# A graph network's last dense pass: three elementwise products moved from GpSimd to VectorE

### What does this kernel compute?

```python
# per node row of 64; s1, o1, s2, o2: scale and offset of the two batch norms
h  = relu(layernorm(x))                 # (x - mean) * rsqrt(var + eps), clipped at 0
h2 = relu(agg1 * s1 + o1 + h)
y  = relu(agg2 * s2 + o2 + h2)
out = x + y
```

### What does the change do?

The three elementwise operations are issued by VectorE instead of GpSimd, with the same operands, semaphores and counts; the difference stands in `f_mean`, and the products come right behind it, ahead of the rest of VectorE's work on the block before.

```diff
@@ GpSimd
-            def f_center(m, b):
-                pool.wait_ge(S["f_mean"], m + 1)
-                if past(m, 2):
-                    pool.wait_ge(S["f_sum"], Q * (m - 1))
-                g.tensor_tensor(out=cols(l_xc[b][:]), in0=cols(l_x1[b][:]), in1=b8(f_stat[:, b, :]),
-                                op=ALU.subtract).then_inc(S["f_xc"], 1)
-
-            def f_scale(m, b):
-                for i, part in enumerate((l_a1, l_a2)):
-                    pool.wait_ge(S[f"f_agg{b}"], (m - b) * 16 + 32 + (32 if isinstance(m, int) and m == NB - 1 else 0))
-                    g.tensor_tensor(out=cols(part[b][:]), in0=cols(part[b][:]),
-                                    in1=bn_s[:, i, 0, :].unsqueeze(1).to_broadcast([128, BLK, D]),
-                                    op=ALU.mult).then_inc(S["f_p"], 1)
-
-            f_center(0, 0)
-            f_scale(0, 0)
-
-            def f_block(m, b):
-                if not isinstance(m, int) or m + 1 < NB:
-                    f_center(m + 1, 1 - b)
-                    f_scale(m + 1, 1 - b)
-
-            by_pairs(pool, NB, f_block, ahead=3)
@@ VectorE
             def f_mean(m, b):
...
+                dve.wait_ge(S["f_mean"], m + 1)
+                if past(m, 2):
+                    dve.wait_ge(S["f_sum"], Q * (m - 1))
+                v.tensor_tensor(out=cols(l_xc[b][:]), in0=cols(l_x1[b][:]), in1=b8(f_stat[:, b, :]),
+                                op=ALU.subtract).then_inc(S["f_xc"], 1)
+
+            def f_scale(m, b):
+                for i, part in enumerate((l_a1, l_a2)):
+                    dve.wait_ge(S[f"f_agg{b}"], (m - b) * 16 + 32 + (32 if isinstance(m, int) and m == NB - 1 else 0))
+                    v.tensor_tensor(out=cols(part[b][:]), in0=cols(part[b][:]),
+                                    in1=bn_s[:, i, 0, :].unsqueeze(1).to_broadcast([128, BLK, D]),
+                                    op=ALU.mult).then_inc(S["f_p"], 1)
@@
             f_mean(0, 0)
+            f_scale(0, 0)
             step.phase()
 
             def f_block(m, b):
                 step.begin(m)
                 if not isinstance(m, int) or m + 1 < NB:
                     f_mean(m + 1, 1 - b)
+                    f_scale(m + 1, 1 - b)
                 dve.wait_ge(S["f_sq"], m + 1)
                 v.tensor_reduce(out=f_stat[:, 2, :], in_=cols(l_sq[0][:]), axis=AX.X, op=ALU.add)\
                     .then_inc(S["f_ss"], 1)
```

### Where does the old version spend its time?

One profiled execution on the slowest core, in us unless ns is written; L12 is line 12 of the kernel. 1 busy time (PEld: TensorE's weight loads), 2 busy tenths in 40 slices (PEclk: granted clock), 3 DMA queues, 4 the chain that ended last, 5 costly groups with the idle time before them and its releaser, 6 DMA issues.

```text
span 5783.4 us, 54340 instructions
## 1 busy us (share of the span) xinstructions
PE 3053.1 (53%) x13700; PEld 2147.5 (37%) x13700; DVE 2889.9 (50%) x5953; ACT 1659.3 (29%) x3124; POOL 3727.1 (64%) x3287
## 2 busy tenths in 40 slices
PE   6863333433343888887444444436444444265556
PEld 4642222222222666665333333325333333242122
DVE  8964444444442666665444444423222222159998
ACT  4521111111112555554323323313222222122222
POOL 8877777777764333332888888845888888625554
PEclk8765555555556888898555555556555555577778
DMA  5521111111113333332111111123111111164443
GB/s 170 193 53 14 14 14 14 14 14 14 14 14 92 144 144 144 144 144 95 20 18 19 18 19 19 18 71 130 19 19 19 19 19 19 13 256 166 164 174 129
DMA packets 442855, 404.15 MB, mean 70 GB/s; under 512 B 388380, under 2 KB 388880, under 8 KB 408944
## 3 DMA queue, kind: packets, MB, share of 16 engines
q1 hardware_dynamic: 51528, 335.42, 15.4%
q0 software_dynamic: 390400, 67.21, 11.9%
q10 hardware_dynamic: 808, 0.17, 0.0%
HBM read 244.29 MB, written 155.27 MB: 69 GB/s over the span
## 4 chain that ended last, share of the span: by engine, by line
issue 24%; POOL 17%; PE 13%; DVE 9%; DMA 4%; ACT 1%; POOLq 0%; DVEq 0%; SPq 0%; ACTq 0%
POOL e_buf L466 11%; PE bank L1217 5%; POOL agg_tab L472 4%; DMA agg_tab<-v_buf,s_idx 3%; PE bank L1209 2%; DVE area L774 2%; DVE m_stat L767 2%; PE bank L1215 1%; PE bank L1362 1%; PE bank L1385 1%; PE bank L1387 1%; PE bank L1389 1%; DVE f_stat L629 1%; DVE f_stat L625 1%; DVE f_stat L628 1%
## 5 line engine op out<-in xcount | busy, mean ns | idle before, releaser
L1196 PE MATMUL bank<-ident,e_key 125*125 125x125 f32 x1600 | 434.7, 431 | 1538.1 <-DVE same L726 773.3
L487 POOL DMA_INDIRECT y_tab<-v_buf,to_i x400 | 794.6, 1987 | 366.4 <-issue 282.3
L1196 PEld LDWEIGHTS bank<-ident,e_key 125*125 125x125 f32 x1600 | 359.8, 318 | 1585.3 <-DVE same L726 801.7
L472 POOL DMA_INDIRECT agg_tab<-v_buf,s_idx x400 | 805.6, 2014 | 215.0 <-issue 133.3
L466 POOL DMA_INDIRECT e_buf<-agg_tab,g_idx x400 | 491.5, 1229 | 189.9 <-issue 121.0
L481 POOL DMA_INDIRECT area<-in_x,end_i x400 | 532.9, 1332 | 123.7 <-issue 121.6
L466 POOL DMA_INDIRECT e_buf<-x_tab,g_idx x400 | 498.7, 1247 | 132.6 <-issue 119.5
L767 DVE TENSOR_REDUCE m_stat<-area 128x8 f32<-128x512 f32 x400 | 272.0, 681 | 354.1 <-ACT area L1068 347.7
L519 POOL TENSOR_SCALAR m_stat<-m_stat 128x32 f32<-128x32 f32 (+1 forms) x400 | 92.9, 232 | 551.4 <-DVE m_stat L767 490.4
L1209 PE MATMUL bank<-ident,area 128*128 128x128 f32 x2000 | 322.5, 313 | 223.3 <-DVE area L774 219.5
L988 ACT ACTIVATE v_buf<-bank 125x128 f32<-125x128 f32 (+2 forms) x400 | 151.4, 380 | 873.4 <-DMA y_tab<-v_buf,to_i 793.7
(11 more groups left out here) (189 smaller groups left out, 7721.0 us busy)
## 6 DMA issues: line engine op xcount, KB each, us to landing
agg_tab<-wide SPq DMA_DIRECT2D x52, 992.0 KB, 12.1
area<-agg_tab SPq DMA_DIRECT2D x48, 1024.0 KB, 6.7
y_tab<-wide SPq DMA_DIRECT2D x24, 1024.0 KB, 4.5
area<-y_tab SPq DMA_DIRECT2D x24, 1024.0 KB, 5.0
area<-in_x SPq DMA_DIRECT2D x24, 1024.0 KB, 8.2
x_tab<-area SPq DMA_DIRECT2D x24, 1024.0 KB, 4.3
blk<-agg_tab SPq DMA_DIRECT2D x24, 1024.0 KB, 7.3
area<-x_tab SPq DMA_DIRECT2D x24, 1024.0 KB, 5.2
```

Source lines behind the costliest of these rows:

```text
L472: g.indirect_dma_start(out=tab[:, :], out_offset=bass.IndirectOffsetOnAxis(ap=s_idx[:, b, e, k:k + 1], axis=0), in_=vals[:, b, k, e, :], i ...
L487: g.indirect_dma_start(out=y_tab[:, :], out_offset=bass.IndirectOffsetOnAxis(ap=to_i[:, e, t:t + 1], axis=0), in_=vals[:, t // GT % 2, t % ...
L1196: return t_.matmul(bank[0:P, at_c:at_c + P], e_key[:, b, e, k:k + 1].to_broadcast([P, P]), idp, start=True, stop=True)
```

### How fast was the old version?

| what | us |
|---|---|
| time, median of 3 (5790.0 to 5796.9) | 5791.78 |
| the profiled execution: time, and its span | 5785.21, 5783.4 |
| a pair of blocks: L942 at 5395.77 to L942 at 5444.67 | 48.9 |
| VectorE busy in 5396.3 to 5445.2 | 47.00 |
| GpSimd busy in 5396.3 to 5445.2 | 25.14 |
| TensorE busy in 5396.3 to 5445.2, granted clock 0.79 | 28.66 |
| L956 (5408.51) to L959 (5424.82), GpSimd working | 16.3 |
| L956 (5436.47) to L959 (5438.93), GpSimd idle | 2.46 |
| three L938 in a row | 1.87 |

### What was expected?

The prediction took a ring per block through TensorE's sums, the loads and VectorE as the bound: 35.1 us, 10.6 more than 24.45, over some 24 turns about 250 us more, so 6040 us, range 5985 to 6120.

### Did it help?

Change in run time: +4.3%.

The kernel takes 6041.63 us (median of 4 runs, 6036.93 to 6044.17) against 5792.1 us before (5790.0 to 5796.9): 1.0429 times as long, 95% interval 1.0411 to 1.0447. That is 249.5 us more.

The account below looks back on a forecast made before the run.

Parts of the forecast that it names:

- The ring's size: Last pass, each block: sums 15.5, loads 7.3, two products 4.6, squares' sum 2.3, root 2.5, relu 2.3, first addition 0.6: 35.1 us.
- the predicted 10.6: Last pass: us a block more than the 24.45 before; over some 24 turns about 250 us.
- The load as a link: Products wait for two loads issued only when TensorE has summed the block before: 7.3 us a turn, difference hidden under it.
- The stretches: VectorE's small instructions stretch while GpSimd runs, L956 to L959 16.3 us against 2.46; the change removes this.
- The other side: If loads land before VectorE reaches the products: VectorE's 21.2 us a block, kernel about 5710 us; chance of faster 0.07.
- TensorE's sums: TensorE's summing of one block in the last pass, with its cold start: 15.5 us of each ring.
- The case of a low clock through all sums: If the clock stayed low through all of TensorE's sums, the kernel would be nearer 6250 us.

### Why was the prediction right?

**The main cause.** The two products were put into VectorE's order ahead of the steps that TensorE waits for, and they themselves wait for a load that goes out only when TensorE has summed the block before. That closes a ring through TensorE, DMA and VectorE once per block, about 35 us long, where a block took about 24.7 us before. With the two products moved behind VectorE's work on the block before, nothing else changed, the kernel took 5824.2 us instead of 6041.6, and with mean and difference moved as well 5698.2 us, against 5792.5 before. The added work is not the cause: in that last kernel VectorE does all of it.

**The ring's size.** The prediction summed it to 35.1 us from rows of before; two turns after took 34.54 and 35.88. Link by link, in the first of them: sums 15.1 (predicted 15.5), load 7.2 (7.3), products 4.4 (4.6), squares' sum 2.3 (2.3), root 2.5 (2.5), relu 2.2 (2.3), first addition 0.8 (0.6). Over the 22 turns from 5222.50 to 5999.27 us the mean was 35.31 us. A block before took 24.74 us in the mean of ten pairs (5230.36 to 5725.11 us), and not the 24.45 of the one pair that the prediction read, so both terms were a little low, and their difference, 10.57 us, met the predicted 10.6. That the predicted 6040 us and the measured 6041.6 agree to 2 us is in part luck: the pass itself grew by 246.6 us, the other 5 us stand ahead of it.

**The load as a link.** The prediction put 7.3 us of load into each turn, with the difference hidden under it. With the loads sent elsewhere at the same moment, so that the products waited for none, the kernel took 5931.8 us: 110 us less, or 4.8 us in each of 23 blocks, which is about the load, 7.2 us, less the 2.3 us of difference that run under it. With the difference back on GpSimd and only the products on VectorE the time stayed at 6035.6 us: the difference was hidden indeed.

**The stretches.** The prediction said that GpSimd's instructions stretch VectorE's small ones and that this would end. Before, an instruction of the root stretches until GpSimd's ends (timeline of the kernel before; POOL is GpSimd, DVE is VectorE):

```profile
5401.72 9.00 POOL L608 TENSOR_TENSOR area<-area,bn_s 128x2048 f32<-128x2048 f32 x2 [3.64 <-DMA area<-agg_tab]
...
5406.21 2.27 DVE L953 TENSOR_REDUCE f_stat<-area 128x32 f32<-128x2048 f32 x1
...
5410.68 3.62 POOL L602 TENSOR_TENSOR area<-area,f_stat 128x2048 f32<-128x2048 f32 x1
5410.79 3.54 DVE L625 TENSOR_SCALAR f_stat<-f_stat 128x32 int32<-128x32 int32 x1
...
5414.89 8.95 POOL L608 TENSOR_TENSOR area<-area,bn_s 128x2048 f32<-128x2048 f32 x2 [0.60 <-DMA area<-agg_tab]
5415.05 4.39 DVE L628 SCALAR_TENSOR_TENSOR f_stat<-f_stat 128x32 f32<-128x32 f32 x1
5419.47 4.42 DVE L629 TENSOR_TENSOR f_stat<-f_stat 128x32 f32<-128x32 f32 x1
```

L625 ends at 5414.33, GpSimd's difference at 5414.30. After, the same steps take 0.18 to 0.19 us each. The seven groups that were stretched (means' scaling, the root's steps, the last addition) fell from 353.6 to 114.0 us of busy time in the pass, and the three new ones added 169.6: VectorE is busy 69 us less over the whole kernel (2889.9 to 2820.9) though it has more to do. So a wait of this kind stands in the profile as busy time, not as idle time before the instruction: VectorE's 47.00 us busy in a pair of 48.9 us before were not all work. The Trainium skill says of this, in SBUF — State Buffer, Who interferes with whom, that VectorE and GpSimd share one pair of ports as an exclusive lock, that in VectorE's 2-port modes whoever issues first holds it for the whole instruction, that VectorE instructions with two inputs in SBUF contend as well, and that a reduce never does. The trace agrees: the 0.18 us of L625 became 3.54, ended with GpSimd's instruction; and the reduce L953 at 5406.21 took 2.27 us while GpSimd worked, against 2.28 where GpSimd has nothing to do. So the gain was real, and the ring hid it: it shows only in the time of the kernel with mean, difference and products all moved behind, 5698.2 us.

**The other side.** As the strongest way to a faster kernel the prediction named VectorE's bare work, 21.2 us a block and about 5710 us, if the loads landed before VectorE came to the products. With mean, difference and products behind the work on the block before they did land in time: a turn took 20.84 us (the first addition of one block to that of the next) and the kernel 5698.2. The condition failed in the change: the loads go out only at TensorE's last sum from those buffers, and by then VectorE stands ahead of the difference and then of the products, 223.1 and 117.2 us in the pass.

**What was mis-sized.** TensorE's sums were taken as 15.5 us every time. They took 15.1 to 16.7 in the 22 turns of the change, 15.9 in the mean, and 16.8 in a turn of the kernel with only the products moved behind the block before, according to when the clock rose. In a turn of 15.1:

```profile
5506.06:5511.18 5.12, 5.12 (x9) 1.74 (x9) 5.08 (x5) 1.10 (x1) 0.00 (x0) 0.63 0.06 26
5511.18:5521.16 9.98, 9.98 (x25) 3.49 (x24) 1.24 (x2) 2.49 (x4) 0.00 (x0) 1.00 0.53 197
5521.19:5540.60 19.41, 0.00 (x0) 0.00 (x1) 14.09 (x18) 2.51 (x2) 0.00 (x0) 0.56 0.28 108
```

The columns are stretch, length, then busy (count) of TensorE, its weight loads, VectorE, ScalarE, GpSimd, then granted clock, DMA share, GB/s. TensorE had stood 19.56 us without a matmul before 5506.06. It starts at the lower level (granted clock 0.50 up to 5508.50, 1.2 GHz) and has the full 2.4 GHz for the last three quarters of the block; the first quarter takes 5.1 us, each of the others 3.3. In the next turn, of 16.55 us, the whole first quarter ran at 0.50 and took 6.4 us, and the second took 3.5 at 0.94. The case of a low clock through all sums, priced at 6250 us, did not come.

### What carries over to other kernels?

An instruction that is moved to another engine takes its waits with it: ask not only what it costs there, but what stands behind it in that engine's order while it waits, and whether what it waits for depends, through a buffer that must come free, on just that work. Where it does, the move closes a ring, and the ring's length is the sum of its links, whatever the engines' busy shares. Put such an instruction behind the last step that others wait for, and time both orders before judging the move: here the same instructions made the kernel 4.3% slower in one place and, with the mean moved along, 1.65% faster in the other.

### What did the runs show of the hardware that was not expected?

On GpSimd a product took 4507 ns in the mean and the difference, of the same shape, 3617 ns; on VectorE they take 2289 and 2293 ns. On GpSimd the two are not alike: the difference reads one value per 64 elements of its second operand, the product a row of 64 that is used again for every column; they differ too in the operation, and the product writes over its first operand. The Trainium skill, GPSIMD Engine Reference, section 3.1, has 4497 ns on GpSimd against 2293 on VectorE for an addition of 2048 elements. The products agree with that, and the difference on GpSimd, 3617 ns, does not. Why it is faster was not tried.
